# Gated linear-attention block: last batch kept in PSUM, root on ScalarE, batch 6 in halves and on GpSimd

**Profiler page.** The page is one execution under the profiler, slowest core; times in us unless marked ns, Lnnn a source line. Parts: engine busy times, 40 slices in busy tenths (PEclk is TensorE's granted clock), DMA queues, the critical chain, the costliest instruction groups (busy, mean ns, idle before and its releaser), DMA issues.

```text
span 166.8 us, 3383 instructions
## 1 busy us (share of the span) xinstructions
PE 153.5 (92%) x932; PEld 118.0 (71%) x932; DVE 139.8 (84%) x551; ACT 125.1 (75%) x319; POOL 109.4 (66%) x206
## 2 busy tenths in 40 slices
PE   5979999999999999999999999999999999999700
PEld 5657989889988786454545545788888888888700
DVE  2897699899988988599999969878698988967864
ACT  3669786999999988888887876994778687364230
POOL 0386776798973689990022175399978869679980
PEclk9999999999999999999999999999999999999995
DMA  5895222021120000000000000000001101011013
GB/s 179 257 384 133 63 65 63 0 65 37 32 63 0 2 6 0 0 0 0 4 0 0 6 0 2 0 0 4 0 2 63 63 4 65 0 63 65 4 63 126
DMA packets 11923, 7.84 MB, mean 47 GB/s; under 512 B 8960, under 2 KB 9728, under 8 KB 11904
## 3 DMA queue, kind: packets, MB, share of 16 engines
q1 hardware_dynamic: 11616, 7.55, 15.0%
q10 hardware_dynamic: 288, 0.08, 0.2%
HBM read 3.43 MB, written 2.10 MB: 33 GB/s over the span
## 4 chain that ended last, share of the span: by engine, by line
PE 55%; DVE 24%; ACT 8%; POOL 6%; issue 5%; DVEq 0%; ACTq 0%; POOLq 0%
PE bank L1135 10%; PE bank L1124 6%; PE bank L1125 6%; PE bank L1126 6%; DVE r_tok L684 5%; DVE pq L698 5%; PE bank L948 5%; DVE r_tok L687 4%; PE bank L1014 3%; PE bank L1060 2%; PE bank L1025 2%; PE bank L1005 2%; PE bank L1003 2%; PE bank L1004 2%; PE bank L965 2%
## 5 line engine op out<-in xcount | busy, mean ns | idle before, releaser
L472 ACT ACTIVATE pq<-bank,bffn 128x512 f32<-128x512 f32 (+1 forms) x24 | 16.4, 686 | 13.6 <-PE bank L1126 13.4
L259 POOL TENSOR_TENSOR rstd<-ve,minus_half 128x4 f32<-128x4 f32 (+1 forms) x25 | 24.7, 987 | 2.1
L1135 PEld LDWEIGHTS bank<-wd,pq 128*128 128x128 f32 x168 | 20.9, 191 | 1.4
L1135 PE MATMUL bank<-wd,pq 128*128 128x128 f32 x168 | 21.0, 274 | 0.0
L739 DVE SCALAR_TENSOR_TENSOR pq<-bank,bffn,pq 128x512 f32<-128x512 f32 (+1 forms) x24 | 17.5, 738 | 3.6 <-PE bank L1126 2.6
L1124 PE MATMUL bank<-x_hi,ffn_hi 128*128 128x512 f32 (+1 forms) x48 | 20.2, 421 | 0.0
L1125 PE MATMUL bank<-x_lo,ffn_hi 128*128 128x512 f32 (+1 forms) x48 | 18.9, 393 | 0.0
L1126 PE MATMUL bank<-x_hi,ffn_lo 128*128 128x512 f32 (+1 forms) x48 | 18.8, 392 | 0.0
L423 ACT ACTIVATE q_stage<-bank,col 128x512 f32<-128x512 f32 x24 | 16.3, 687 | 2.6 <-PE bank L948 1.5
L257 POOL TENSOR_SCALAR nm<-mv 128x4 f32<-128x4 f32 x23 | 5.1, 223 | 17.7 <-DVE mv L581 17.4
L1003 PE MATMUL bank<-first_hi,xT_hi 128*128 128x512 f32 x32 | 14.4, 451 | 0.0
(11 more groups left out here) (150 smaller groups left out, 437.0 us busy)
## 6 DMA issues: line engine op xcount, KB each, us to landing
x_tok<-in_x SPq DMA_DIRECT2D x8, 256.0 KB, 6.5
tx_tok<-xn_tok SPq DMA_DIRECT2D x16, 128.0 KB, 2.5
out<-pq SPq DMA_DIRECT2D x7, 256.0 KB, 2.0
r_tok<-in_w_ffn SPq DMA_DIRECT2D x1, 341.0 KB, 6.8
r_tok<-in_w_first SPq DMA_DIRECT2D x1, 320.0 KB, 3.5
out<-pq SPq DMA_DIRECT2D x2, 128.0 KB, 1.8
row<-in_rows SPq DMA_DIRECT2D x1, 192.0 KB, 6.4
wd<-in_w_down SPq DMA_DIRECT2D x1, 192.0 KB, 6.8
```

What stands on the lines that cost most here:

```text
L259: return pool.tensor_tensor(rstd[i][:, b, ts], ve[i][:, b, ts], minus_half[:, ts], ALU.pow)
L472: act.activation(sg[n % 2][0:m], gate_of(n)[0:m], ACT.Silu, bias=bffn[0:m, c:c + 1]).then_inc(sg_ready, 1)
L1135: last = pe.matmul(dst[:, t * P:(t + 1) * P], hid[b % 2][0:m, c, t * P:(t + 1) * P], wd[0:m, c], start=(c == 0), stop=(c == CHUNKS - 1))
```

**Timings so far.**

| | before |
|---|---|
| median of 3 runs | 168.56 us (168.51 to 168.8) |
| profiled execution, own time | 168.63 us |
| its span in the trace | 166.8 us |
| busy: PE / DVE / ACT / POOL | 92% / 84% / 75% / 66% |
| chain that ended last, by engine | PE 55%, DVE 24%, ACT 8%, POOL 6%, issue 5% |
| granted TensorE clock, mean | 0.987 of full speed |

**Task.**

```python
xn = layernorm(x)
# s: linear attention, residual + layernorm (g1, b1), gated FFN, residual + layernorm (g2, b2)
gate = x1 @ Wg + bg                      # 128 -> 341
up   = x1 @ Wu + bu
u2   = x1 + (silu(gate) * up) @ Wd + bd
s    = (u2 - mean(u2)) * rsqrt(var(u2) + 1e-5) * g2 + b2
# g: three cycles of a coupling network on xn, then silu
out  = x + s * g
```

**Change tried.** Batch 6: its down products go into two PSUM banks (one of them free only after `finish` of batch 4), each half with its own signal; VectorE adds the residual and takes statistics by halves, one of them between the chunks of batch 7. ScalarE takes the square root of variance + eps, VectorE the reciprocal and -mean * rstd; ScalarE writes the normalized rows to SBUF, and GpSimd multiplies and adds them. Batch 7: TensorE completes tiles 0 and 1 before it begins tiles 2 and 3; residual, statistics, centring stay in PSUM, the mean is subtracted without a negated copy, and the root comes from ScalarE too. In the steady state GpSimd prepares the rows of batch b+1 ahead of `rstd` of batch b-1 (before: of batch b), and batch 5's rows after all `rstd`. The store of batch 6 is issued between the two half stores of batch 7.

```diff
+        ps_down_6 = [bank[1], bank[5]]
...
-            for b in range(BATCHES - 1):
+            for b in range(BATCHES - 2):
                 sp.wait_ge(y_ready, b + 1)
                 sp.dma_start(out_dram[b], yb[b % 2]).then_inc(y_stored[b % 2], 16)
...
+            store_last(0)
+            b = BATCHES - 2
+            sp.wait_ge(y_ready, b + 1)
+            sp.dma_start(out_dram[b], yb[b % 2]).then_inc(y_stored[b % 2], 16)
+            store_last(1)
...
+            def multiply_rows(b):
+
                 pool.wait_ge(un_ready, b + 1)
+                pool.wait_ge(mn_ready, b + 1)
+                pool.wait_ge(y_stored[b % 2], 16 * (b // 2))
+                pool.tensor_tensor(yb[b % 2], un[b % 2], tx_tok[:, b], ALU.mult).then_inc(multiplied, 1)
+
+            def add_rows_to(b):
+
+                pool.wait_ge(multiplied, b - BATCHES + 4)
                 pool.wait_ge(y_ready, b)
...
                 pool.tensor_tensor(yb[b % 2], yb[b % 2], x_tok[:, b], ALU.add).then_inc(y_ready, 1)
...
-            for b in range(BATCHES):
-                gate_rows(b)
-                if b == BATCHES - 1:
-                    pool.wait_ge(mn_ready, b)
-                    finish(BATCHES - 3)
-                if b >= 1:
-                    rstd_of(2, b - 1)
-            for half, tiles in enumerate(HALVES):
-                power(2, BATCHES - 1, tiles, half).then_inc(rstd_ready[2], 1)
+            gate_rows(0)
+            gate_rows(1)
+            for b in range(1, BATCHES - 1):
+                gate_rows(b + 1)
+                rstd_of(2, b - 1)
+            for b in (BATCHES - 3, BATCHES - 2):
+                multiply_rows(b)
+                add_rows_to(b)
...
+            def root(b, tiles, half):
+
+                act.wait_ge(mv_ready[2], b + half + 1)
+                ts = slice(tiles[0], tiles[-1] + 1)
+                act.activation(std[:, b % 2, ts], mv[2][:, b, ts, 1], ACT.Sqrt, bias=eps[:, 0:1]).then_inc(root_ready, 1)
...
+            act.activation(spare[:], offset[:], ACT.Sqrt)
+            root(BATCHES - 2, range(TILES), 0)
+            norm_2(BATCHES - 2)
+            for half, tiles in enumerate(HALVES):
+                root(BATCHES - 1, tiles, half)
...
+            def residual_6(half):
+                b = BATCHES - 2
+                tiles = HALVES[half]
+                dve.wait_ge(down_ps, b + half + 1)
...
+                dve.tensor_tensor(u2[b % 2][:, ts], src, x1g[:, b, ts], ALU.add).then_inc(u2_ready, 1)
+                dve.wait_ge(u2_ready, b + half + 1)
+                for t in tiles:
+                    last = dve.bn_stats(st[2][:, b, t], u2[b % 2][:, t])
...
+            def rstd_6():
+                b = BATCHES - 2
+                dve.wait_ge(root_ready, 1)
+                link(dve.reciprocal(rstd[2][:, b], std[:, b % 2]))
+                dve.scalar_tensor_tensor(out=nmr[2][:, b], in0=mv[2][:, b, :, 0], scalar=-1.0, in1=rstd[2][:, b],
+                                         op0=ALU.mult, op1=ALU.mult).then_inc(late_ready, 1)
...
                 for t in HALVES[half]:
-                    last = dve.tensor_tensor(u2[b % 2][:, t], ps_last[t][:, 0:D], x1g[:, b, t], ALU.add)
+                    last = dve.tensor_tensor(ps_last[t][:, 0:D], ps_last[t][:, 0:D], x1g[:, b, t], ALU.add)
...
                 hidden(CHUNKS * b + 1)
                 if b + EARLY < BATCHES:
                     o3(b + EARLY)
+                if b == last:
+                    residual_6(0)
                 hidden(CHUNKS * b + 2)
-                if b >= 1:
+                if 1 <= b < last:
                     residual_2(b - 1)
 
-            last = BATCHES - 1
+            residual_6(1)
+            moments(2, last - 1)
             residual_last(0)
+            rstd_6()
             measure_last(0)
+            moments(2, last, HALVES[0])
             residual_last(1)
-            moments(2, last, HALVES[0])
             measure_last(1)
-            negate_mean(last, HALVES[0], 0)
             moments(2, last, HALVES[1], half=1)
-            negate_mean(last, HALVES[1], 1)
+            dve.wait_ge(un_ready, last - 1)
             for half in range(2):
                 centre_last(half)
-            finish(last - 1)
-            for half in range(2):
+                rstd_last(half)
                 finish_last(half)
```

More of the change, by code:

```diff
@@ L79, in gated_block @@
         sign = sb("sign", [P, 1])
-        spare = sb("spare", [P, 1])
+        spare, eps = sb("spare", [P, 1]), sb("eps", [P, 1])
+        std = sb("std", [P, 2, TILES])
         offset, minus_mean, minus_mean_sign = sb("offset", [P, 1]), sb("minus_mean", [P, 1]), sb("minus_mean_sign", [P, 1])
@@ L182, in gated_block @@
         st_ready, mv_ready = [[sem(f"{n}{i}") for i in range(3)] for n in ("st_ready", "mv_ready")]
-        mean_ready = sem("mean_ready")
         rstd_ready = [None, sem("rstd_ready1"), sem("rstd_ready2")]
@@ L200, in gated_block @@
         g_ready, mn_ready, y_ready = sem("g_ready"), sem("mn_ready"), sem("y_ready")
+        y_last, multiplied, root_ready, late_ready = [
+            sem(n) for n in ("y_last", "multiplied", "root_ready", "late_ready")]
         y_stored = [sem("y_stored0"), sem("y_stored1")]
@@ L230, in _, with store_last @@
                                  xn_tok[:, b, :, frm:frm + 2 * BLK]).then_inc(blocks_moved[b], 16)
-            for b in range(BATCHES - 1):
+            for b in range(BATCHES - 2):
                 sp.wait_ge(y_ready, b + 1)
                 sp.dma_start(out_dram[b], yb[b % 2]).then_inc(y_stored[b % 2], 16)
-            b = BATCHES - 1
-            for half, tiles in enumerate(HALVES):
-                sp.wait_ge(y_ready, b + half + 1)
+            def store_last(half):
+                b = BATCHES - 1
+                tiles = HALVES[half]
+                sp.wait_ge(y_last, half + 1)
                 sp.dma_start(out_dram[b][:, tiles[0] * D:(tiles[-1] + 1) * D],
                              u2[b % 2][:, tiles[0]:tiles[-1] + 1].rearrange("p t d -> p (t d)")).then_inc(y_stored[b % 2], 16)
+            store_last(0)
[3 more added lines that the diff above has]
+            store_last(1)
             sp.wait_ge(y_stored[0], 16 * (BATCHES // 2))
@@ L250, in link, with power @@
                 pool.wait_ge(pool_step, steps[0])
[L252 to L259, removed]
+            def power(i, b):
+                pool.wait_ge(mv_ready[i], b + 1)
+                pool.tensor_scalar(nm[i][:, b], mv[i][:, b, :, 0], -1.0, 0.0, ALU.mult, ALU.add)
+                link(pool.tensor_scalar(ve[i][:, b], mv[i][:, b, :, 1], 1.0, LN_EPS, ALU.mult, ALU.add))
+                return pool.tensor_tensor(rstd[i][:, b], ve[i][:, b], minus_half[:], ALU.pow)
             def norm_x(b):
@@ L270, in rstd_of @@
                 pool.tensor_tensor(nmr[i][:, b], nm[i][:, b], rstd[i][:, b], ALU.mult).then_inc(rstd_ready[i], 1)
-            def finish(b):
+            def multiply_rows(b):
                 pool.wait_ge(un_ready, b + 1)
+                pool.wait_ge(mn_ready, b + 1)
[3 more added lines that the diff above has]
+                pool.wait_ge(multiplied, b - BATCHES + 4)
                 pool.wait_ge(y_ready, b)
-                pool.wait_ge(y_stored[b % 2], 16 * (b // 2))
-                link(pool.tensor_tensor(yb[b % 2], un[b % 2], tx_tok[:, b], ALU.mult))
                 pool.tensor_tensor(yb[b % 2], yb[b % 2], x_tok[:, b], ALU.add).then_inc(y_ready, 1)
@@ L475, in norm_2 @@
             def norm_2(b):
[L476 to L480, removed]
+                if b == BATCHES - 2:
+                    act.wait_ge(late_ready, 1)
+                else:
+                    act.wait_ge(rstd_ready[2], b + 1)
+                if 1 <= b < BATCHES - 3:
+                    act.wait_ge(y_ready, b)
                 for t in range(TILES):
-                    last = act.activation(un[b % 2][:, t] if b == BATCHES - 3 else ps_un[:, t], u2[b % 2][:, t],
+                    last = act.activation(un[b % 2][:, t] if b >= BATCHES - 3 else ps_un[:, t], u2[b % 2][:, t],
                                           ACT.Identity, scale=rstd[2][:, b, t:t + 1], bias=nmr[2][:, b, t:t + 1])
                 last.then_inc(un_ready, 1)
+            def root(b, tiles, half):
+                act.wait_ge(mv_ready[2], b + half + 1)
+                ts = slice(tiles[0], tiles[-1] + 1)
+                act.activation(std[:, b % 2, ts], mv[2][:, b, ts, 1], ACT.Sqrt, bias=eps[:, 0:1]).then_inc(root_ready, 1)
             act.dma_start(eye, w_small[:, EYE:EYE + P]).then_inc(eye_loaded, 16)
@@ L541, in _ @@
             tanh_z(SLOTS - 1)
-            for b in range(BATCHES + 1):
-                if b < BATCHES:
-                    if b >= 1:
[L545 to L549, removed]
+            for b in range(BATCHES):
+                if b >= 1:
+                    silu_gate(CHUNKS * b)
+                silu_gate(CHUNKS * b + 1)
+                if b + EARLY < BATCHES:
+                    scale_xn(b + EARLY)
+                silu_gate(CHUNKS * b + 2)
```

(86 more changed lines are left out.)

**Effect.** The edit hardly moved the run time (-0.4%).

| | before | after |
|---|---|---|
| median time | 168.69 us (168.46 to 169.39, 20 runs) | 168.11 us (167.53 to 169.26, 20 runs) |
| ratio, 95% interval | | 0.996 [0.9948, 0.9972] |
| span of the profiled execution | 166.8 us | 165.6 us |
| median span of the runs | 166.8 us (24 other runs, beside experiments 1 to 4) | 165.9 us |
| VectorE, from batch 6's last residual to its last operation | 155.00 to 164.63 = 9.63 us | 155.48 to 162.84 = 7.36 us |

The kernel became 0.58 us faster; 2.3 were forecast, from the 168.56 us then known to 166.3. The two traces split the span's 1.2 us: VectorE's tail is 2.27 us shorter, but it starts 0.48 us later and the end behind it is 0.59 us longer (2.27 - 0.48 - 0.59 = 1.20). The times gained less than the spans.

What follows compares the result with a forecast made beforehand. The prediction took the end to hang on batch 6's detour through GpSimd, ScalarE and VectorE. VectorE loses 2.86 us, about 2.3 net after small operations and hand-overs, from the 168.56 us then known to 166.3, range 165.7 to 167.2.

Steps and rivals of the forecast that it cites:

- the forecast's own sum: VectorE's tail: 2.86 us lost, less small operations and hand-overs, leaves about 2.3 us; VectorE ends near 162.3.
- GpSimd's power off the path, batch 6 off VectorE: Tail after TensorE's last matmul: VectorE loses 1.47 us idle and batch 6's passes of 0.70 and 0.69, 2.86 us.
- small operations and hand-overs: VectorE's tail: two small operations more net, 0.2 us each, and 0.1 to 0.2 us of hand-overs with ScalarE.
- Small operations of 0.2 us each: VectorE's tail: three reciprocals and one product against two negations, each estimated at 0.2 us from GpSimd's small operation.
- Double buffers absorb nearly all: First rstd, at 122.1 instead of 118.27 us: double buffers of gate and up absorb nearly all of the 2.6 us.
- the 2.6 us feared: ScalarE wants the first rstd at 119.47, it ends at 122.1; reaching TensorE undamped, the time would be 168.9 us.
- some tenths: Batch 6's store, starting about 0.5 us ahead, may delay the last half store by this; halved residuals about pay for it.

Runs made afterwards that it cites:

- experiments 1 to 4: Changed kernel with one alteration each: extra rows spread, 167.51 us; batch 5's addition later, 167.45; batch 6 stored from ScalarE's queue, 167.93; no store of batch 6, 167.08.

**Why the prediction was wrong.**

The prediction said 166.3 us (165.7 to 167.2); the kernel took 168.11, so it was faster as forecast, but by 0.58 us and not by 2.3. The main cause: the change shortens VectorE's tail by 2.27 us, and its own new order and new traffic cost about 1.5 us of span in three places: a small product held up beside GpSimd (0.6), a late first rstd (0.2) and the store of batch 6 just ahead of the last one (0.7). With all three taken away the kernel took 166.24 us. That this is the forecast's number is in part luck: the forecast had kept the store and had set a gain against it. With the store kept and the other two taken away, the kernel took 167.05 us. Against the forecast's own sum the two traces lack 1.1 us (1.2 of span gained, 2.3 forecast): 0.6 for the product and 0.48 by which TensorE hands over later, while the store's cost met its gain. In the median times another part is lost outside the span.

- **GpSimd's power off the path, batch 6 off VectorE.** The forecast said that VectorE would no longer idle 1.47 us for batch 6's norm, nor spend 0.70 + 0.69 us on it, less 0.5 to 0.6 us for small operations and hand-overs: 2.3 us. The mechanism held, and so did the size: from its last residual of batch 6 to its last operation VectorE took 7.36 us instead of 9.63. But the agreement of the size is luck: a loss of 0.6 us that was not in this sum (the next point) met a gain of 0.66 us that the forecast had counted elsewhere (the point on the store).
- **Small operations of 0.2 us each: the step that failed.** One of them, the product of mean and reciprocal, took 0.75 us, since GpSimd was adding batch 5's rows just then, and it lay on the path. With GpSimd's addition held until after it, the product took 0.16 us, VectorE's stretch 6.75 us instead of 7.36, and the kernel 167.45 us. The Trainium skill, "SBUF — State Buffer", section "Who interferes with whom", says that a VectorE instruction with two SBUF inputs contends with a GpSimd instruction that reads SBUF, and that the order of issue decides which of them blocks. The trace agrees: GpSimd's addition began first (157.09 us), and the product ended at 158.37 us, 0.02 behind it.
- **"Double buffers absorb nearly all" of the late first rstd: put at nothing, and it cost 0.26 us.** The rstd came at 122.06 us, as forecast, and ScalarE waited 2.51 us. VectorE's product then came late for the buffer of the second next chunk, and TensorE lost 0.26 us in one step at 126 us. The profile shows TensorE busy all the time from 126 to 155 us, and it did not get this back. Of the 2.6 us feared, nine tenths were absorbed. With the same extra rows spread one pass at a time, TensorE's step was 0.02 us and the median span 0.2 us shorter.
- **Batch 6's store "some tenths", paid for by the statistics in halves: about right as a pair.** Behind VectorE's end the span ran 2.76 us instead of 2.17; without that store it ran 2.17 us again and the kernel took 167.08 us. Against these 0.59 us stands the 0.66 us that the residual and the statistics in halves take off VectorE's stretch. The store was ready only 0.1 us ahead of VectorE's end and not 0.5, as GpSimd came a microsecond later than forecast (162.74 against 161.7 us). The cost has two parts: the last store was issued 0.3 us behind VectorE's end, where it is issued at once without the other, and it landed 2.0 us later and not 1.7. Issuing batch 6's store from ScalarE's queue took the first part away and gained nothing that can be measured (167.93 us), for the last store then landed only 2.5 us after its issue. The Trainium skill, "DMA: Bandwidth & Descriptors", section "Issuing engines are not separate DMA queues", says that DMAs of all issuing engines run on the same 16 DMA engines; this agrees.
- **The time outside the span was taken as fixed.** It was 1.75 to 1.94 us in all 35 known runs of the kernel before, and 2.35 to 3.06 in 8 of 20 runs of the kernel after; the median time gained 0.3 us less than the median span. Over 2.2 us it was in 21 of 67 runs of the kernel after and its altered forms together: in 1 of 12 with the rows spread, in 5 of 12 with the later addition, in 2 of 10 without batch 6's store, so none of the three costs is its only cause. What makes it is open, and was not tried by itself.
- **Also open:** TensorE falls another 0.16 us behind between 126 and 155 us without a wait, with the rows spread too (0.17). This is a small difference of pace, and its cause was not tried.

**What to carry to other kernels.**

When work moves to an engine that was off the path, look at what it will do at the same moment as the engine on the path: here a product of four columns, on the path, took 0.75 us instead of 0.16 beside GpSimd's rows. A store that becomes ready just ahead of the last store belongs in the sum with its issue and its traffic both; here it cost 0.6 to 0.7 us of span, and a queue of its own did not help. And a reordering made for the tail has to be paid where it starts: spread over the batches with spare time, the extra rows cost TensorE 0.02 us instead of 0.26. A number that comes out as forecast can hide two errors: here one of 0.6 us stood against one of 0.66.

**What the runs showed of the hardware.**

Beside a product or an addition of GpSimd on 128x512 elements, VectorE was stretched where it read both tensors from SBUF. The trace of before had it already: four such operations took 2.19 us beside GpSimd's product of 1.37 us, and 1.14 us without one. Its timeline:

```profile
101.18 2.19 DVE L713 SCALAR_TENSOR_TENSOR xn_tok<-tx_tok,ab,xn_tok 128x128 f32<-128x128 f32 x4
...
101.32 1.37 POOL L295 TENSOR_TENSOR x1g<-x1n,row 128x512 f32<-128x512 f32 x1
...
104.19 1.14 DVE L713 SCALAR_TENSOR_TENSOR xn_tok<-tx_tok,ab,xn_tok 128x128 f32<-128x128 f32 x4
```

Not every overlap does it. In the tail of the same trace four such operations that began during GpSimd's power of 128x4 elements took 1.14 us, as alone, and it was GpSimd's next product that took longer, 0.36 us instead of 0.20:

```profile
159.02 1.02 POOL L259 TENSOR_TENSOR rstd<-ve,minus_half 128x4 f32<-128x4 f32 x1
...
159.55 1.14 DVE L784 SCALAR_TENSOR_TENSOR pq<-pq,nm,tx_tok 128x128 f32<-128x128 f32 x4
...
160.12 0.36 POOL L270 TENSOR_TENSOR nmr<-nm,rstd 128x4 f32<-128x4 f32 x1
```

After the change, VectorE's last two scalings, one operand of which is in PSUM, took 0.61 us beside GpSimd's addition, hardly more than half of the 1.13 us that four with both in SBUF had taken alone. ScalarE's table for the root took 1.28 us, the next activation began 0.01 us behind it, and going from the root (157.09) to the norm (158.41) and back to the root (159.96) loaded no table again.
